# Probability transposes as 64-row pairs in two banks, ahead of the next scores, and output projections in slots 54 to 62

**Trace summary.** How to read it: one execution, slowest core, us unless ns; L and a number is a source line. 1 busy time by engine, 2 the same in 40 slices (tenths; PEclk the granted TensorE clock), 3 DMA queues, 4 the chain that set the end, 5 groups by cost and what they waited for, 6 DMA issues and landing times.

```text
span 327.2 us, 5252 instructions; the slowest of 8 cores (325.6 to 327.2 us)
## 1 busy us (share of the span) xinstructions
PE 315.8 (96%) x1660; PEld 215.4 (66%) x1660; DVE 259.5 (79%) x499; ACT 260.1 (79%) x574; POOL 222.5 (68%) x207
## 2 busy tenths in 40 slices
PE   8999999999899999999999999999899999999995
PEld 8688788887555655555554555555367788888884
DVE  3876888886799999899988888988886676666663
ACT  2878888885699999999999899898972577777762
POOL 2445777894089998999998898879961535555510
PEclk9999999999999999999999999999999999999999
DMA  6486565430000030000300000000000002333000
GB/s 178 132 233 179 139 167 147 132 96 3 0 0 4 0 96 3 0 2 0 95 5 0 0 2 1 3 0 0 2 0 4 0 0 98 96 96 98 1 0 33
DMA packets 21533, 16.74 MB, mean 51 GB/s; under 512 B 3289, under 2 KB 17410, under 8 KB 21506
## 3 DMA queue, kind: packets, MB, share of 16 engines
q1 hardware_dynamic: 21506, 16.41, 17.9%
HBM read 16.14 MB, written 0.26 MB: 50 GB/s over the span
## 4 chain that ended last, share of the span: by engine, by line
PE 80%; DVE 9%; ACT 7%; POOL 2%; issue 2%; DVEq 0%; POOLq 0%
PE psA L1013 13%; PE psA L35 9%; PE psA L36 8%; PE psA L39 8%; PE psO L1039 8%; PE psT L1030 8%; PE psY L35 5%; PE psY L39 5%; PE psY L36 5%; ACT e L821 4%; DVE neg_max L624 3%; PE psT L890 2%; PE psM L35 2%; PE psM L39 2%; PE psM L36 2%
## 5 line engine op out<-in xcount | busy, mean ns | idle before, releaser
L821 ACT ACTIVATE e<-psA,neg_max 128x512 f32<-128x512 f32 x128 | 87.5, 699 | 2.9 <-DVE neg_max L624 2.5
L624 DVE TENSOR_REDUCE neg_max<-psA 128x1 f32<-128x512 f32 x128 | 81.9, 681 | 8.5 <-PE psA L1013 8.2
L556 DVE TENSOR_TENSOR e<-psA,e 128x512 f32<-128x512 f32 (+1 forms) x68 | 44.8, 659 | 35.0 <-ACT e L759 30.1
L463 POOL TENSOR_TENSOR e<-e 128x512 f32<-128x512 f32 x48 | 63.8, 1328 | 5.6
L759 ACT ACTIVATE e<-psA 128x512 f32<-128x512 f32 (+1 forms) x68 | 39.0, 574 | 25.6 <-PE psA L39 23.5
L457 POOL TENSOR_SCALAR e<-e,recips 128x512 f32<-128x512 f32 x48 | 41.9, 873 | 14.9 <-DVE recips L628 14.7
L828 ACT ACTIVATE room<-psT 128x512 f32<-128x512 f32 x60 | 36.9, 614 | 7.1 <-PE psT L1030 6.7
L435 POOL TENSOR_TENSOR wd_lo<-raw_d,wd_hi 128x512 fp32r<-128x512 f32 x15 | 20.3, 1355 | 31.5 <-ACT wd_hi L743 31.5
L1030 PEld LDWEIGHTS psT<-ident,e 128*128 128x128 f32 x240 | 25.2, 140 | 21.9 <-issue 20.1
L1030 PE MATMUL psT<-ident,e 128*128 128x128 f32 x240 | 39.3, 286 | 0.1
L1013 PEld LDWEIGHTS psA<-k_hi,q_hi 64*128 64x128 f32 x128 | 12.0, 183 | 35.3 <-issue 17.7
(11 more groups left out here) (198 smaller groups left out, 734.0 us busy)
## 6 DMA issues: line engine op xcount, KB each, us to landing
raw_g<-in_L_ffn_Wg_dram SPq DMA_DIRECT2D x16, 256.0 KB, 3.0
raw_u<-in_L_ffn_Wu_dram SPq DMA_DIRECT2D x16, 256.0 KB, 3.5
raw_d<-in_L_ffn_Wd_dram SPq DMA_DIRECT2D x16, 256.0 KB, 4.3
room<-in_L_attn_Wq_dram SPq DMA_DIRECT2D x4, 256.0 KB, 6.1
room<-in_L_attn_Wk_dram SPq DMA_DIRECT2D x4, 256.0 KB, 6.2
room<-in_L_attn_Wv_dram SPq DMA_DIRECT2D x2, 256.0 KB, 5.3
room<-in_L_attn_Wo_dram SPq DMA_DIRECT2D x2, 256.0 KB, 5.5
x_a<-in_L_attn_X_dram SPq DMA_DIRECT2D x2, 128.0 KB, 2.6
```

What stands on the lines that cost most here:

```text
L463: nc.gpsimd.tensor_tensor(e1[:, i % E1], e1[:, i % E1], e2[:, i % E2], ALU.add).then_inc(probs_pool, 1)
L556: nc.vector.tensor_tensor(hid[:, g % 2, at], psU[g % 2][:, at], gate[:, g % 2, at], ALU.mult).then_inc(hid_done, 1)
L624: nc.vector.tensor_reduce(neg_max[:, i % E1, n:n + 1], psA[i % 2][:, n], axis=AX_X, op=ALU.max, negate=True).then_inc(max_done, 1)
L821: nc.scalar.activation(e, psA[i % 2][:, n], ACT.Exp, bias=neg_max[:, i % E1, n:n + 1], accum_out=sums[:, i % E1, n:n + 1]).then_inc(exp_do ...
```

**Old kernel.**

| | before |
|---|---|
| time, median of 3 | 328.94 us |
| profiled execution: its time | 329.04 us |
| profiled execution: its span | 327.2 us (cores 325.6 to 327.2) |
| TensorE busy | 315.8 us, 96% |
| ScalarE busy | 260.1 us, 79% |
| VectorE busy | 259.5 us, 79% |
| GpSimd busy | 222.5 us, 68% |
| granted TensorE clock | 1.00 on every core |
| transposes of the probabilities (L1030, psT) | 240 of mean 286 ns, from 97.2 to 241.6 us |
| copies of them (L828) | 60 of mean 614 ns |

**Computes.**

```python
x = x + 0.5 * ffn(layernorm(x))         # 8 experts, each silu(x Wg) * (x Wu) @ Wd, 512 wide
x = x + attn(layernorm(x))
x = x + 0.5 * ffn(layernorm(x))

def attn(X):
    Q, K = X @ Wq[h] + bq[h], X @ Wk[h] + bk[h]      # 128 wide: halves 1 and 2 of 64
    V = X @ Wv[h] + bv[h]                            # 64 wide
    P = softmax(Q1 K1' / 8) - lam * softmax(Q2 K2' / 8)
    O = P @ V
    Y = concat_heads(O) @ Wo + bo
    return layernorm(Y) * gamma_beta * 0.2
```

**Modification.** The transposes become pairs on 64 rows: rows 0 to 63 go to the first bank of a two-bank `psT`, rows 64 to 127 to the second, and the copy puts both together. The second bank takes the place of `psY`. The v projections now use `psO` (v 1 the second bank of `psT`), the output projections use `psM` and so come when the q and k projections are done, in slots 54 to 62. `o_hi` and `o_lo` of all head pairs are kept, in the room of the used q and k weights. In each slot the transposes stand ahead of `score(i + 1)`. The last four transposes use other banks than before.

```diff
-    OB = 2
-    o_hi, o_lo = m.sb("o_hi", [P, OB, S], F32R), m.sb("o_lo", [P, OB, S], F32R)
+    o_hi = [wqk_hi[:, 2 * g:2 * g + 2].rearrange("p h c -> p (h c)") for g in range(PAIRS)]
+    o_lo = [wqk_lo[:, 2 * g:2 * g + 2].rearrange("p h c -> p (h c)") for g in range(PAIRS)]
...
-    psT, psO, psY, psM = m.ps("psT", [P, J, P]), m.ps("psO", [P, S]), m.ps("psY", [P, S]), m.ps("psM", [P, S])
+    psT, psO, psM = m.ps("psT", [P, 2, S]), m.ps("psO", [P, S]), m.ps("psM", [P, S])
-    psD = psY
+    psB, psD = psT[:, 0], psT[:, 1]
...
-    M_AT = {2 * n + 1: ("v", n) for n in range(2 * J)}
+    BESIDE = ("v", 1)
+    M_AT = {2 * n - 1: [("v", n)] for n in range(2, 2 * J)}
+    M_AT[1] = [("v", 0), BESIDE]
...
     WEIGH = [(13, 13), (15, 13), (17, 14), (19, 14)]
-    O_HIGH, O_LOW, O_PROJECT = (20, 15), (21, 16), (22, 17)
+    WEIGH_FIRST = [15, 15, 17, 19]
+    O_HIGH, O_LOW = (20, 15), (21, 16)
+    PROJECT_AT = {54: [0], 56: [1, 2], 58: [3], 60: [4], 62: [5]}
...
     def bank_t(i):
-        if i >= SPARE_T:
-            n, bank = divmod(i - SPARE_T, 2)
-            return psA[n][:, bank].rearrange("p (k q) -> p k q", q=P)
-        return psT[:]
+        return {SPARE_T: psA[0], SPARE_T + 2: psA[1], SPARE_T + 3: psA[0]}.get(i, psT)
+
+    def turned(i):
+        return bank_t(i)[:, :, 0:J * D].rearrange("p n (k q) -> p k n q", q=D)
+
+    def kept(i):
+        h, qt = ORDER[i]
+        return probs_kq[:, h % HB, :, qt * P:(qt + 1) * P].rearrange("p k (n q) -> p k n q", q=D)
...
-            nc.scalar.activation(probs_kq[:, h % HB, :, qt * P:(qt + 1) * P], bank_t(i), ACT.Copy).then_inc(copied_act, 1)
+            nc.scalar.activation(kept(i), turned(i), ACT.Copy).then_inc(copied_act, 1)
...
         def transpose_p(i):
-            if i >= SPARE_T:
+            if i == 0:
+                pe.wait_ge(*read(BESIDE))
+            if i in (SPARE_T, SPARE_T + 2):
                 pe.wait_ge(exp_done, 2 * (SLOTS - 1 + (i - SPARE_T) // 2))
+            elif i == SPARE_T + 3:
+                wait_copied(SPARE_T + 1)
             else:
-                wait_copied(i)
+                wait_copied(min(i, SPARE_T))
             pe.wait_ge(*mixed(i))
             for kt in range(J):
-                last = nc.tensor.matmul(bank_t(i)[:, kt], e1[:, i % E1, kt * P:(kt + 1) * P], ident[:], start=True, stop=True, is_transpose=True)
+                for n, rows in enumerate((slice(0, D), slice(D, P))):
+                    last = nc.tensor.matmul(bank_t(i)[:, n, kt * D:(kt + 1) * D], e1[rows, i % E1, kt * P:(kt + 1) * P], ident[rows, rows],
+                                            start=True, stop=True, is_transpose=True)
             last.then_inc(probs_T, 1)
...
             for i in range(SLOTS):
+                for past in turned_at(i):
+                    transpose_p(past)
                 if i + 1 < SLOTS:
                     score(i + 1)
-                for past in turned_at(i):
-                    transpose_p(past)
...
                 for kt, lag in enumerate(WEIGH):
-                    if (g := pair_due(i, lag)) is not None:
+                    if (g := pair_due(i, lag)) is not None and g > 0:
                         weigh_v(g, kt)
-                if (g := pair_due(i, O_PROJECT)) is not None:
+                    if i == WEIGH_FIRST[kt]:
+                        weigh_v(0, kt)
+                for g in PROJECT_AT.get(i, []):
                     project_o(g)
```

More of the change, by code:

```diff
@@ L133, in program @@
     psA = [m.ps(f"psA{i}", [P, 2, S]) for i in range(2)]
-    psT, psO, psY, psM = m.ps("psT", [P, J, P]), m.ps("psO", [P, S]), m.ps("psY", [P, S]), m.ps("psM", [P, S])
+    psT, psO, psM = m.ps("psT", [P, 2, S]), m.ps("psO", [P, S]), m.ps("psM", [P, S])
     psG, psU = [psA[0][:, n] for n in range(2)], [psA[1][:, n] for n in range(2)]
-    psD = psY
+    psB, psD = psT[:, 0], psT[:, 1]
     psH = [psM[:, 0:HS], psO[:, 0:HS]]
-    psR = [psY[:, 0:HS].rearrange("p (j e) -> p j e", e=E), psT[:]]
-    psR = [rows[:, 0:HALF] for rows in psR]
+    psR = [rows[:, 0:HS].rearrange("p (j e) -> p j e", e=E) for rows in (psD, psB)]
     tiles = [slice(half * HALF, (half + 1) * HALF) for half in range(HALVES)]
@@ L245, in program @@
     FIRST = [("k", 0), ("q", 0), ("k", 1), ("q", 1)]
-    FIRST_BANK = [psT[:].rearrange("p k q -> p (k q)"), psO[:], psA[1][:, 0], psM[:]]
+    FIRST_BANK = [psB, psO[:], psA[1][:, 0], psM[:]]
     HV = H // 2
-    M_AT = {2 * n + 1: ("v", n) for n in range(2 * J)}
+    BESIDE = ("v", 1)
+    M_AT = {2 * n - 1: [("v", n)] for n in range(2, 2 * J)}
+    M_AT[1] = [("v", 0), BESIDE]
     for h in range(H - 2):
         early = {H - 4: (0, 1), H - 3: (-1, 0)}.get(h, (0, 2))
-        M_AT[h * QT + early[0]] = ("k", h + 2)
-        M_AT[h * QT + early[1]] = ("q", h + 2)
-    M_ORDER = FIRST + [M_AT[i] for i in sorted(M_AT)]
+        M_AT[h * QT + early[0]] = [("k", h + 2)]
+        M_AT[h * QT + early[1]] = [("q", h + 2)]
+    M_ORDER = FIRST + [use for i in sorted(M_AT) for use in M_AT[i]]
     M_HEADS = [use for use in M_ORDER if use[0] != "v"]
@@ L258, in bank_m @@
     def bank_m(use):
-        return psY[:] if use[0] == "v" else psM[:]
+        return psD if use == BESIDE else psO[:] if use[0] == "v" else psM[:]
     def before_m(use):
-        same_bank = V_USES if use[0] == "v" else M_HEADS
+        if use == BESIDE:
+            return None
+        same_bank = [v for v in V_USES if v != BESIDE] if use[0] == "v" else M_HEADS
         n = same_bank.index(use)
@@ L538, in small_biases @@
             dve.wait_ge(rows_turned, 1)
-            nc.vector.tensor_scalar(bq_s[:], psT[:, 0, 0:H], SCORE_SCALE, None, ALU.mult).then_inc(bias_done, 1)
-            nc.vector.tensor_copy(bk_s[:], psT[:, 0, H:2 * H]).then_inc(bias_done, 1)
-            nc.vector.tensor_copy(bo_s[:], psT[:, 0, 2 * H + PAIRS:BIAS_ROWS]).then_inc(bias_done, 1)
+            nc.vector.tensor_scalar(bq_s[:], psB[:, 0:H], SCORE_SCALE, None, ALU.mult).then_inc(bias_done, 1)
+            nc.vector.tensor_copy(bk_s[:], psB[:, H:2 * H]).then_inc(bias_done, 1)
+            nc.vector.tensor_copy(bo_s[:], psB[:, 2 * H + PAIRS:BIAS_ROWS]).then_inc(bias_done, 1)
             dve.wait_ge(bias_done, 6)
-            nc.vector.tensor_scalar(bv_s[:], psT[:, 0, 2 * H:2 * H + PAIRS], one_minus_lam[:], None, ALU.mult).then_inc(bias_done, 1)
+            nc.vector.tensor_scalar(bv_s[:], psB[:, 2 * H:2 * H + PAIRS], one_minus_lam[:], None, ALU.mult).then_inc(bias_done, 1)
         def split_q(n, piece):
@@ L642, in copy_p @@
             dve.wait_ge(probs_T, i + 1)
-            nc.vector.tensor_copy(probs_kq[:, h % HB, :, qt * P:(qt + 1) * P], bank_t(i)).then_inc(copied_dve, 1)
+            nc.vector.tensor_copy(kept(i), turned(i)).then_inc(copied_dve, 1)
         def low_o(g):
             dve.wait_ge(o_hi_done, g + 1)
-            nc.vector.scalar_tensor_tensor(o_lo[:, g % OB], psO[:], bv_s[:, g:g + 1], f32(o_hi[:, g % OB]), ALU.add, ALU.subtract).then_inc(o_lo_done, 1)
+            nc.vector.scalar_tensor_tensor(o_lo[g], psO[:], bv_s[:, g:g + 1], f32(o_hi[g]), ALU.add, ALU.subtract).then_inc(o_lo_done, 1)
         def low_last_o(half):
             dve.wait_ge(o_hi_done, LAST + half + 1)
-            nc.vector.scalar_tensor_tensor(o_lo[:, LAST % OB, cols[half]], psH[half], bv_s[:, LAST:LAST + 1], f32(o_hi[:, LAST % OB, cols[half]]),
+            nc.vector.scalar_tensor_tensor(o_lo[LAST][:, cols[half]], psH[half], bv_s[:, LAST:LAST + 1], f32(o_hi[LAST][:, cols[half]]),
                                            ALU.add, ALU.subtract).then_inc(o_lo_done, 1)
@@ L691, in attention @@
                     low_o(g)
-                if i - M_READ in M_AT:
-                    use = M_AT[i - M_READ]
+                for use in M_AT.get(i - M_READ, []):
                     if use[0] != "v":
@@ L827, in copy_p @@
             act.wait_ge(probs_T, i + 1)
-            nc.scalar.activation(probs_kq[:, h % HB, :, qt * P:(qt + 1) * P], bank_t(i), ACT.Copy).then_inc(copied_act, 1)
+            nc.scalar.activation(kept(i), turned(i), ACT.Copy).then_inc(copied_act, 1)
         def high_o(g):
-            wait(act, wo_done, g - OB + 1)
             act.wait_ge(pv_done, g + 1)
-            nc.scalar.activation(o_hi[:, g % OB], psO[:], ACT.Identity, bias=bv_s[:, g:g + 1]).then_inc(o_hi_done, 1)
+            nc.scalar.activation(o_hi[g], psO[:], ACT.Identity, bias=bv_s[:, g:g + 1]).then_inc(o_hi_done, 1)
         def high_last_o(half):
-            act.wait_ge(wo_done, LAST - OB + 1)
             act.wait_ge(pv_done, LAST + half + 1)
-            nc.scalar.activation(o_hi[:, LAST % OB, cols[half]], psH[half], ACT.Identity, bias=bv_s[:, LAST:LAST + 1]).then_inc(o_hi_done, 1)
+            nc.scalar.activation(o_hi[LAST][:, cols[half]], psH[half], ACT.Identity, bias=bv_s[:, LAST:LAST + 1]).then_inc(o_hi_done, 1)
         def attention():
@@ L860, in attention_end @@
             act.wait_ge(wo_done, LAST - 1)
```

(48 more changed lines are left out.)

**Predicted.** TensorE was taken as the limit in attention, with ScalarE close behind. Of some 0.15 us less per slot, at most 0.13 could be kept; about half, 0.07 us for 58 slots, gave 4 us less: 325.0 us, range 320.0 to 330.0.

**After the run.** Change in run time: +0.75%.

| | before | changed |
|---|---|---|
| time, median | 328.91 us | 331.48 us |
| ratio | | 1.0075, 95% interval 1.0055 to 1.0095 |
| profiled span | 327.2 us | 329.7 us |
| TensorE busy | 315.8 us, 96% | 304.0 us, 92% |
| ScalarE / VectorE / GpSimd busy | 260.1 / 259.5 / 222.5 us | 258.2 / 258.8 / 222.4 us |

What follows compares the result with a forecast made beforehand.

Steps and rivals of the forecast that it cites:

- TensorE is the limit, a pair overlaps, and a block falls from 0.41 us to 0.21 to 0.30: Attention stage: TensorE works 19.8 to 20.0 of 20 us; paired 64-row transposes overlap, so a slot's four cost 0.21 to 0.30 us.
- the forecast 0.15 us: Each attention slot of about 2.34 us: the cheaper block of transposes takes some 0.15 us off TensorE's work.
- The named way to a slower kernel: Pairs don't overlap, block takes 0.5 to 0.6 us: 0.1 us more per slot, about 335 us; slower at all: chance 0.24.
- Moving the block ahead of the scores only shifts the step from full array to half array: In each slot, transposes before the next scores: the switch between full-array and half-array work only changes place, at no counted cost.
- That chain comes to about 4.4 us, 2.2 per slot, so it cuts close: Exponentials to exponentials two slots on, with scores behind the 0.60 us copy: about 4.4 us, so half the gain seems likely.
- The output projections held to slots 54 to 62 count as zero: Five output projections leave the stretch before slot 54 and return after it, where q and k projections have ended: zero.
- The gain of 4 us: Whole kernel: 0.07 us less in each of 58 slots, 4 us less in all, 325.0 us.
- 8 us as the most that ScalarE's share allows: ScalarE's 18.86 of 20 us is 2.21 us per slot, so a slot gives at most 0.13 us, 8 us in 60.

Runs made afterwards that it cites:

- run 614: Not a follow-up run: in "out of one bank in one run 614 ns", run means one unbroken stretch of data, and 614 ns is the copy's average time.

**Why the prediction was wrong.**

**The main cause.** With the transposes put ahead of the next scores, the scores stand behind ScalarE's copy of the previous slot's transposes, as well as behind the exponentials. That order costs 6.2 us: with it alone undone the changed kernel took 325.27 us and not 331.48. A kernel with the scores first again and nothing added but that they wait for this copy took 329.95 us, so the wait alone is 4.7 us of the 6.2. The other 1.5 us are the difference that is left. They go with the transposes' 0.27 us in front of the scores; no run isolates that part. The shortest distance from the exponentials to the scores shows both: 0.05 us with the scores first, 0.54 with the wait added, 0.81 in the changed kernel.

**TensorE is the limit, a pair overlaps, and a block falls from 0.41 us to 0.21 to 0.30: right.** The block measured 0.27 us (194.97 to 195.24 us in the changed kernel). Where TensorE alone set the pace, a slot with a q or k projection went from 2.19 us (188.78 to 190.97 before) to 2.04 (190.53 to 192.57), the forecast 0.15 us; the next such slot waited for a copy and took 2.40. The named way to a slower kernel, pairs that don't overlap and a block of 0.5 to 0.6 us, didn't happen; the kernel became slower in another way. By the Trainium skill, "TensorEngine Tiling (Array Packing)", Gotcha 1: PSUM Pressure, different row tiles write to different PSUM banks; the change is built so, and no run here puts a pair in one bank.

**"Moving the block ahead of the scores only shifts the step from full array to half array": the step that failed.** The prediction counted the move as nothing on TensorE, and its cost only as a chain that just fits. As work on TensorE it is nearly nothing. As a dependence it costs 6.2 us. There is a ring: the exponentials of slot i - 1 free the bank for the scores of slot i + 1, these feed VectorE's maxima, and these the exponentials. In the kernel with pairs and the scores first, scores started 0.05 us after the exponentials (190.26 to 190.31 us) while the 0.59 us copy ran beside them, and the transposes 0.8 us later found it done. In the changed kernel the same gap was 0.82 us (194.42 to 195.24): the copy and the block lie inside the ring. Of 59 blocks of transposes 35 started 0.05 us after a copy ended. TensorE waited 12.9 us for copies where the kernel before shows no such wait among its matmuls.

**"That chain comes to about 4.4 us, 2.2 per slot, so it cuts close": the term that was mis-sized.** The prediction saw the chain from exponentials over the copy, the block, the scores and the maxima to the exponentials two slots on, and allowed half of the possible gain for it. As durations it is even shorter than forecast: in the changed kernel from the exponentials at 192.99 us to the end of the first maximum at 196.90, and the exponentials can follow 0.12 us later (the shortest distance seen), 4.03 us. But they began only at 197.74, because ScalarE had the next copy and a copy of k to do first (196.69 to 197.90). Over slots 25 to 59 the exponentials began more than 0.2 us after their first maximum in 18 of 35 slots, and in 18 of 35 the maxima began over 0.1 us later after the start of their scores than the shortest 0.97 us; these delays come to 10.6 and 10.9 us. VectorE and ScalarE were each over 85% busy from 110 to 210 us. So two slots took 4.87 us on average, and not 4.4: slots 24 to 60 took 2.44 us each (87.71 us over 36), against 2.41 before and 2.35 with the scores first. The sum of durations left out that the engines do other work in a fixed order in between.

**The output projections held to slots 54 to 62 count as zero: right within 1 us.** In the kernel before, that part alone gave 328.44 us against 329.15, 0.7 us less.

**The gain of 4 us: too large for this kernel, and near another one by luck.** The prediction took 8 us as the most that ScalarE's share allows, and half of it off for the new order's chain. The pairs, the banks and the held projections without the new order took 325.27 us, close to the forecast 325.0; but no chain behind the copy is in that kernel, so the agreement is a coincidence. Even there the full 8 us didn't come, only 3.6 to 3.9: ScalarE and VectorE are busy 19.0 to 19.8 of 20 us between 110 and 150 us. The Trainium skill, "TensorEngine Tiling (Array Packing)", PSUM Bottleneck, warns that after a fourfold speedup of TensorE the copy out of PSUM may become the bottleneck; the traces agree in part: what bounded the changed kernel was where the copy (0.60 us) stood, not its throughput, as ScalarE was idle 2.1 us of 20 from 110 to 130 us.

**The same order in the kernel before.** With full transposes the order costs more, 10.9 us, though the waits view gives only 4.1 us to the copy. Read from start to start, the copy delays 28 of the transposes' blocks by 7.2 us in all. And TensorE's own steps get longer there: the shortest step between each two kinds of work, summed over the 51 slots from the scores of slot 6 to those of slot 57, gives 46.0 us with the transposes first and 42.5 in the kernel before, 3.5 us more. The two together are 10.7 us, an estimate from the traces that comes near the measured price; no run takes one without the other. In the changed kernel the same sum is 38.9 us against 38.5 with the scores first, so there the order costs TensorE next to nothing in steps.

**What stays open.** Giving the full transposes a second bank from slot 17 on lowered the order's price from 6.7 to 2.9 us in slots 24 to 60, and left 4.65 us in the slots before, where the second bank came only at the end. How the first slots would do with two banks was not tried, nor pairs with two buffers, which would need four banks. The split of the 6.2 us into 4.7 for the wait and 1.5 for the block is that of the whole time; in slots 24 to 60 of the profiled executions the wait made 1.6 of 3.1 us.

**What to carry to other kernels.**

Before moving work ahead of the operation that closes a ring between engines, list all that the moved work waits for: its waits move into the ring with it, and these can cost more than its own time (here 4.7 us against 1.5). Keep what depends on a copy behind the work that is ready as soon as the ring turns, so that the copy runs beside it. And don't size a chain through other engines by its durations alone when these engines have other work in a fixed order: here 4.0 us of durations took 4.87 us on average, because a busy engine isn't free at the moment its input comes.

**What the runs showed of the hardware.**

- Two transposes on 64 rows each, with 64 columns moved, overlap: eight took 0.27 us from the first start to the scores behind them, and 0.33 to a projection (191.12 to 191.45 us with the scores first). Four full ones took 0.41 us to a projection and 0.58 to scores. The single matmul is recorded at 223 ns in the median, a full one at 273.
- A step between row-split and full-array work costs about 0.1 us beyond the streaming. In the kernel with pairs the transposes start 0.24 us after the last score step (190.88 to 191.12 us); before, full transposes started 0.34 us after it (194.02 to 194.36). With pairs the step isn't saved: it moves behind the block, to the full-array projection that follows it (0.33 us and not 0.27).
- ScalarE's copy of 128 x 512 out of two banks in runs of 64 took 613 ns on average, out of one bank in one run 614 ns: gathering costs nothing here.
- The total of the waits view is not the price of a wait. In the kernel with the wait alone, TensorE's matmuls waited 10.7 us for the copy and the time rose by 4.7; in the kernel before with only the order changed they waited 4.1 us (7.2 read from start to start, as matmul ends are modelled) and the time rose by 10.9.
